# Head 3 of the first attention pass moved ahead of the stage boundary, with a new order of the second sequence's preparation

## The diff under test

FirstPass.EARLY goes from 3 to 4: the scores and maxima of head 3 are now issued at the end of the layers, and the last block begins with head 4. In that block:

- the turning of the first group's maxima and their negation stand first on TensorE and ScalarE;
- GpSimd splits the first group's maxima ahead of setting the frame of the values and the experts' constants, and it takes the two third parts over from VectorE;
- the second sequence's projections use the PSUM tiles o_t_quad and o_back, so scores_b is free for the second pass, whose first head waits no longer for the values and the first parts;
- the second pass follows the first at a distance (LAG) of 7 heads;
- the steps of the preparation are counted from FIRST = 4: the projection of q and k stands at step 7, behind the first head of the second pass, that of the values at step 8, the rest parts on VectorE at step 7 and the addition of the values' bias at step 10.

```diff
--- before.py
+++ after.py
@@ -178,7 +178,7 @@
     LAST, IN = range(2)

     GH = 4
-    EARLY = 3
+    EARLY = 4

     def __init__(self, sb, steps, env):
         self.env, self.X, self.S, self.mhalf, self.ident = env, env["X"], env["S"], env["mhalf"], env["ident"]
@@ -1084,8 +1084,9 @@
                             for s in range(3):
                                 first_pass.scores(pe, A_BANKS, 1, s)
                     if n == ITEMS + 5:
-                        for s in range(3):
-                            first_pass.scores(pe, A_BANKS, 2, s)
+                        for m in (2, 3):
+                            for s in range(3):
+                                first_pass.scores(pe, A_BANKS, m, s)
                     if n == ITEMS + 2:
                         pe.wait_ge(cin.w_ok.sem, 1)
                         cin.project(pe, 0)
@@ -1301,7 +1302,8 @@
                             first_pass.maxima(dve, A_BANKS, 1)
                     if n == ITEMS + 5:
                         cin.statistics(dve, cin.LAST, 1, 1, ffn.upd, ffn.upd.at(7))
-                        first_pass.maxima(dve, A_BANKS, 2)
+                        for m in (2, 3):
+                            first_pass.maxima(dve, A_BANKS, m)
                     if n == ITEMS + 2:
                         for part in (cin.rest_part, cin.third_part):
                             for k in range(2):
@@ -1334,7 +1336,7 @@
         QH, MG = 4, 4
         HEADS = NB * H2
         NQ, NU = HEADS // QH, HEADS // MG
-        LAG = MG + 4
+        LAG = MG + 3
         first_pass = env["first_pass"]
         MX, red = first_pass.MX, first_pass.red
         assert MG == first_pass.MG
@@ -1369,7 +1371,7 @@
                           [OX[:, :, :, :].rearrange("p i c w -> p (i c w)"), banks(A)[2]],
                           [a[0][:, :, :].rearrange("p h s -> p (h s)").bitcast(F32) for a in (QS, KS)])
             whole_tile = lambda a: a[:, :, :].rearrange("p t d -> p (t d)")
-            cin.open(1, OP[:, :], [OP[:, :], banks(B)[2]], banks(B)[1],
+            cin.open(1, OP[:, :], [OP[:, :], OX[:, :, :, :].rearrange("p i c w -> p (i c w)")], OP[:, :],
                      [whole_tile(moe.T[1]), whole_tile(moe.PO[1]), moe.AT[1][:, :], whole_tile(moe.U[1]), moe.UT[1][:, :]])


@@ -1407,15 +1409,16 @@
                 @block.gpsimd
                 def _(pool):
                     cin.power(pool, cin.IN, 1, 1)
-                    for u in range(2):
-                        last = pool.memset(VS[u][:, :, :, :], 0.0)
-                    last.then_inc(vs_zero.sem, 1)
-                    pool.wait_ge(vs_zero.sem, 1)
-                    for u in range(2):
-                        last = pool.memset(VS[u][:, :, :, D2:D2 + 1], 1.0)
-                    last.then_inc(vs_zero.sem, 1)
-                    pool.wait_ge(vs_zero.sem, 2)
-                    moe.set_constants(pool)
+
+                    def set_values_frame():
+                        for u in range(2):
+                            last = pool.memset(VS[u][:, :, :, :], 0.0)
+                        last.then_inc(vs_zero.sem, 1)
+                        pool.wait_ge(vs_zero.sem, 1)
+                        for u in range(2):
+                            last = pool.memset(VS[u][:, :, :, D2:D2 + 1], 1.0)
+                        last.then_inc(vs_zero.sem, 1)
+                        pool.wait_ge(vs_zero.sem, 2)

                     def split_maxima(u):

@@ -1455,6 +1458,12 @@
                         u, m = group_done(step), step - LAG
                         if u is not None:
                             split_maxima(u)
+                        if u == 0:
+                            set_values_frame()
+                            moe.set_constants(pool)
+                        if step == LAG:
+                            for k in range(2):
+                                cin.third_part(pool, 1, k)
                         if m >= 0:
                             cut_future(m)
                         if step == HEADS + 2:
@@ -1480,6 +1489,8 @@
                         pe.wait_ge(red.sem, red.at(u * MG + MG - 1))
                         if u >= 1:
                             pe.wait_ge(nm.sem, nm.at(u - 1))
+                        if u == 1:
+                            pe.wait_ge(cin.rest.sem, cin.rest.at(1))
                         turned = len([n for n in range(NQ) if turn_step(n) < step])
                         if turned:
                             pe.wait_ge(st.sem, st.at(turned - 1))
@@ -1506,6 +1517,8 @@
                             pe.wait_ge(vs.sem, vs.at(n))
                             if n >= 1:
                                 pe.wait_ge(os_.sem, os_.at(n - 1))
+                            else:
+                                pe.wait_ge(cin.vst.sem, cin.vst.at(1))
                         for j in pieces:
                             for c in range(QH):
                                 last = pe.matmul(OP[CW * c:CW * (c + 1), j * P:], VS[n % 2][:, j, c, :],
@@ -1528,15 +1541,12 @@
                     for step in STEPS:
                         u, m = group_done(step), step - LAG
                         for s in range(3):
+                            if u == 0 and s == 0:
+                                turn_maxima(u, step)
                             if step < HEADS:
                                 first_pass.scores(pe, banks(A), step, s)
-                            if u is not None and s == 2:
+                            if u is not None and u >= 1 and s == 2:
                                 turn_maxima(u, step)
-                            if m == 0 and s == 1:
-                                pe.wait_ge(cin.vst.sem, cin.vst.at(1))
-                            if m == 0 and s == 2:
-                                pe.wait_ge(cin.rest.sem, cin.rest.at(1))
-                                pe.wait_ge(cin.p1.sem, cin.p1.at(1))
                             if m >= 0:
                                 scores_less_maxima(m, s)
                         if step == FIRST:
@@ -1544,8 +1554,10 @@
                         if step == FIRST + 2:
                             cin.turn(pe, 1, 1)
                         if step == FIRST + 3:
+                            pe.wait_ge(nm.sem, nm.at(0))
                             cin.project(pe, 1)
                         if step == FIRST + 4:
+                            pe.wait_ge(cin.rest.sem, cin.rest.at(1, 1))
                             cin.project_values(pe, 1)
                         if m >= 0:
                             n, c = divmod(m, QH)
@@ -1629,6 +1641,7 @@
                         act.wait_ge(sc2.sem, sc2.at(m, s + 1))
                         act.activation(PT[n % 3][c][:, lo:hi], B[:, lo:hi], ACT.Exp).then_inc(ex.sem, 1)

+                    negate(0)
                     cin.normed(act, cin.IN, 1, 0)
                     cin.normed(act, cin.LAST, 1, 1)
                     cin.normed(act, cin.IN, 1, 1)
@@ -1706,11 +1719,10 @@
                         if step == FIRST + 1:
                             cin.add(dve, 1, 1)
                             cin.statistics_of_sum(dve, 1, 1)
-                        if step == FIRST + 5 - (FIRST > 0):
-                            for part in (cin.rest_part, cin.third_part):
-                                for k in range(2):
-                                    part(dve, 1, k)
-                        if step == FIRST + 6 - (FIRST > 0):
+                        if step == LAG:
+                            for k in range(2):
+                                cin.rest_part(dve, 1, k)
+                        if step == FIRST + 6:
                             cin.values(dve, 1)
                         if step < HEADS:
                             maxima(step)
```

## What the kernel has to compute

```python
x = x + _layernorm(_L0_attn_ref(_layernorm(x, axis=-1), L0_attn_filt), axis=-1)
x = x + _layernorm(_L0_ffn_ref(_layernorm(x, axis=-1), ...), axis=-1)
x = x + _layernorm(_L1_attn_ref(_layernorm(x, axis=-1), ...), axis=-1)
x = x + _layernorm(_L1_ffn_ref(_layernorm(x, axis=-1), ...), axis=-1)

def _L1_attn_ref(x, w_attn, b_attn, w_proj, b_proj):
    ...
    H = N_HEAD          # 16
    D = C // H          # 8
    qkv = x @ w_attn + b_attn
    ...
    attn = jnp.einsum('bhqd,bhkd->bhqk', q, k) * scale
    attn = jnp.where(mask, attn, jnp.float32(-jnp.inf))
    probs = jax.nn.softmax(attn, axis=-1)
    out = jnp.einsum('bhqk,bhkd->bhqd', probs, v)
    ...
    return out @ w_proj + b_proj
```

## Baseline

| | |
|---|---|
| time, median of 3 | 393.99 us (393.44 to 394.11) |
| the profiled execution: its own time, and the span of its slowest core | 396.46 us, 394.7 us |
| spans of the 8 cores | 389.8 to 394.7 us |
| busy: TensorE, VectorE, ScalarE, GpSimd | 322.2, 288.7, 239.4, 206.4 us |
| share of the chain that ended last: TensorE, VectorE, GpSimd, ScalarE | 26%, 7%, 2%, 1% |
| last stage, first matmul | 249.8 us from the span's start |
| DMA of a group's split maxima, from issue to landing | 1.5 to 1.8 us |

### One profiled run, no edit

How to read it: one execution, slowest core, us unless ns; L and a number is a source line. 1 busy time by engine, 2 the same in 40 slices (tenths; PEclk the granted TensorE clock), 3 DMA queues, 4 the chain that set the end, 5 groups by cost and what they waited for, 6 DMA issues and landing times. The chain is left out here.

```text
span 394.7 us, 8137 instructions; the slowest of 8 cores (389.8 to 394.7 us)
## 1 busy us (share of the span) xinstructions
PE 322.2 (82%) x2772; PEld 207.5 (53%) x2772; DVE 288.7 (73%) x788; ACT 239.4 (61%) x590; POOL 206.4 (52%) x301
## 2 busy tenths in 40 slices
PE   0546699989999899999986838579999998969990
PEld 0213367767666676667766536245554543635540
DVE  5548899968869687795946356888878845688686
ACT  4334588778867679676777721357766676243561
POOL 2228677945737566374703020338777675050564
PEclk9959899999999999999999987988999999976886
DMA  7424412511105536110110057033222000000001
GB/s 169 136 53 123 110 39 50 171 29 29 29 0 122 122 85 138 32 45 2 29 39 2 1 134 196 17 89 84 64 63 62 3 1 3 2 0 0 1 13 40
DMA packets 21654, 22.96 MB, mean 58 GB/s; under 512 B 6610, under 2 KB 17518, under 8 KB 21486
## 3 DMA queue, kind: packets, MB, share of 16 engines
q1 hardware_dynamic: 20302, 22.09, 22.6%
q10 hardware_dynamic: 544, 0.26, 0.2%
q0 software_dynamic: 768, 0.10, 0.1%
HBM read 11.70 MB, written 2.62 MB: 36 GB/s over the span
## 5 line engine op out<-in xcount | busy, mean ns | idle before, releaser
L1630 ACT ACTIVATE probs_t<-scores_b 128x512 f32<-128x512 f32 (+1 forms) x96 | 44.3, 522 | 19.9 <-PE scores_b L1499 19.4
L403 DVE TENSOR_REDUCE maxima<-scores_a 128x1 f32<-128x512 f32 (+1 forms) x116 | 48.3, 483 | 7.5 <-PE scores_a L395 7.2
L884 POOL TENSOR_TENSOR rnorm<-sumsq,mhalf 128x16 f32<-128x16 f32 x16 | 46.6, 2911 | 3.0 <-DVE sumsq L1271 1.2
L393 PE MATMUL scores_a<-k_stack,q_stack 128*128 128x512 bf16 (+1 forms) x116 | 32.8, 316 | 7.4 <-DVE maxima L403 4.6
L1124 ACT ACTIVATE o_t<-o_ps 128x512 f32<-128x512 f32 x16 | 9.6, 597 | 39.5 <-PE o_ps L924 39.5
L880 POOL TENSOR_TENSOR rot_a<-rot_a,rot_b 128x512 f32<-128x512 f32 x16 | 20.4, 1272 | 24.3 <-DVE rot_b L1261 24.3
L1499 PE MATMUL scores_b<-q_stack,k_stack 128*128 128x512 bf16 (+3 forms) x128 | 31.7, 306 | 1.2 <-DVE S L365 0.7
L853 POOL TENSOR_TENSOR rot_a<-rot_a,rot_b 128x512 f32<-128x512 f32 x16 | 20.3, 1270 | 21.7 <-DVE rot_b L1211 21.7
L395 PE MATMUL scores_a<-mk 128*128 128x128 bf16 x116 | 25.9, 227 | 0.0
L1451 POOL TENSOR_SCALAR_AFFINE_SELECT probs_t<-probs_t 128x384 f32<-128x384 f32 x64 | 24.2, 410 | 3.2 <-ACT probs_t L1630 3.0
L393 PEld LDWEIGHTS scores_a<-k_stack,q_stack 128*128 128x128 bf16 x116 | 11.5, 101 | 21.1 <-DVE maxima L403 15.9
(11 more groups left out here) (264 smaller groups left out, 960.3 us busy)
## 6 DMA issues: line engine op xcount, KB each, us to landing
vx<-v SPq DMA_DIRECT2D x32, 130.0 KB, 2.4
k_stack<-qk_split SPq DMA_DIRECT2D x8, 288.0 KB
q_stack<-qk_split SPq DMA_DIRECT2D x8, 288.0 KB
k_stack<-stack_zeros SPq DMA_DIRECT2D x2, 896.0 KB
q_stack<-stack_zeros SPq DMA_DIRECT2D x2, 896.0 KB
wq<-in_L_ffn_wqkv SPq DMA_DIRECT2D x2, 768.0 KB, 8.8
qk_split<-qk_parts SPq DMA_DIRECT2D x6, 256.0 KB, 3.9
w_routed<-in_L_ffn_Wr SPq DMA_DIRECT2D x1, 1024.0 KB, 7.4
```

Source lines behind the costliest of these rows:

```text
L393: pe.matmul(o, q[:, h, i * P:(i + 1) * P], k[:, h, 0:(i + 1) * P], start=True, stop=False, skip_group_check=True)
L403: last = dve.tensor_reduce(self.MX[m // self.MG % 2][:, m % self.MG, i:i + 1], self.tile(banks, i), AX, ALU.max)
L884: pool.tensor_tensor(rn[:, :], ss[:, :], mhalf[:, :], ALU.pow).then_inc(q["rn"].sem, 1)
L1630: act.activation(PT[n % 3][c][:, lo:hi], B[:, lo:hi], ACT.Exp).then_inc(ex.sem, 1)
```

## Expected

TensorE was taken to set the pace from about 270 us to the heads' end; 2.1 + 0.8 + 1.1 - 1.4, about 2.5 us of delay carried to the end, gave 396.3 us, between 393.4 and 398.4.

## On the chip

Run time went up by 2.3%.

The changed kernel takes 403.61 us (402.17 to 404.01) against 394.05 us before in the same runs; the ratio is 1.0229 (95% interval 1.0193 to 1.0265). The profiled execution took 402.17 us, its slowest core 400.4 us. A quotient of the medians given here differs from the ratio by up to 0.15 points.

A forecast was written before the change was run, and what follows sets the result against it.

The forecast's parts named there:

- the first mechanism: On TensorE the projection now stands behind the second pass's first head, so it starts near 262.5 us instead of 257.44.
- The block begins 1.7 us later, the power of the norm comes near 255.7 us, the split maxima land near 261.4: Last block's start: head 3's maxima (1.69 us) move ahead; GpSimd's power was at 253.49 us; last DMA goes out near 259.8.
- The projection, behind the first head, starts near 262.5 us: TensorE's program order: the second pass's first head gains about 2 us, but the projection behind it slips from 257.44 us.
- ScalarE loads the table near 267.2 and head 1 of the second pass starts near 269 us: Exponentials' table on ScalarE, before at 262.18 us; then 1.28 us plus a 0.6 us exponential; head 1 before at 266.84.
- The values' projection costs 1.1 us, one head of scores 0.8, VectorE's two third parts give 1.4 back, and part of the delay is hidden in the heads bound by maxima: At head 1 of the second pass: work still undone, less VectorE's saving, makes the loss about 2.5 us.
- The shorter distance appears only as a possible gain: Distance between the passes: with the freed VectorE it might bring TensorE's full pace forward by 2 us; no cost was booked.
- The delay is carried to the end: From about 270 us to the end of the heads TensorE sets the pace, so about 2.5 us stays lost.
- The way that was named for the other side: Parts finish early enough for TensorE's full pace to come 2 us earlier, giving 392.0 us; chance of faster 0.17.

## Afterwards

### Why the direction was right and the size was not

The prediction said 396.3 us, between 393.4 and 398.4; the kernel took 403.61 us, 2.29% more than before. The sign and the first mechanism, the projection behind the second pass's first head, held; the sum was nearly four times too small (about 2.5 us, where 9.6 were measured).

**The main cause** is the move of head 3 into the layers, with the steps of the preparation counted from the block's first head. With that undone alone the ratio fell from 1.0229 to 1.0075, about 6 of the 9.6 us. It acts in two ways. The block begins 1.6 us later (1.92 us instead of 0.33 after the end of head 2's maxima), and the preparation begins with it; with the projection in front and distance eight, putting head 3 back, and the first negation behind the norms, brought 1.1%. And the projection moves from step 6 to step 7, into the same step as the second pass's first head and behind it in TensorE's list, where it waits for a DMA that it doesn't need. Putting the projection in front, and nothing else, brought the first product with the values 6.2 us forward, of 7.0 lost, and the ratio down to 1.0134.

The shorter distance has a share in that collision, since it moved the second pass's first head from step 8 to step 7. The distance alone set back to eight, with head 3 ahead and the projection at its place, was not run. With the projection in front besides, it gave 1.0063, so it stays open how much of the 6 us would have come back that way as well.

**The second cause** is the distance of seven heads itself. Setting it to eight brought 0.7% with head 3 ahead and the projection first, and about 1.2% with head 3 back. The second figure compares two chips; in the medians of the eight cores the span ended 1.9 us earlier in the first case and 2.6 in the second, 0.5 and 0.65%. At seven, turning, negating, splitting and writing a group's maxima has to fit into three steps of about 2.2 us, and TensorE waits for the DMA, 2.0 to 3.1 us per core with head 3 back; at eight no core waited. The shares depend on the order in which things are undone and are not a sum of independent terms.

**The low clock** is a part of the delay. In the changed kernel the projection ran at a granted clock of 0.57 to 0.70 and the values' projection at 0.50. Idle matmuls put into TensorE's DMA wait kept the clock at 1.00 through the projection on two of the eight cores, and there the first exponential came 2.2 us earlier and the first product 2.4 to 3.1 us earlier than in the changed kernel. The order weighs more: with the projection in front the clock was still 0.50 to 0.54 while it ran, and 6.2 us came back.

Step by step, on the scale of the trace before (the changed kernel's profiled core ended head 2's maxima 1.6 us later, which is taken off here):

- *The block begins 1.7 us later, the power of the norm comes near 255.7 us, the split maxima land near 261.4.* Right to half a microsecond: the power came at 255.7, and the second pass's first head started at 261.9.
- *The projection, behind the first head, starts near 262.5 us.* Right in kind, 1.4 us short: it started at 263.9. The later pieces of head 7's own scores stood behind the same wait and were done between the first head's pieces, at half clock.
- *ScalarE loads the table near 267.2 and head 1 of the second pass starts near 269 us.* Short by 2.1 and 2.3 us: 269.4 and 271.3. The late start of the projection is 1.4 of that. The rest is the stretch from the projection to the table load, 5.41 us where 4.74 had been read off: the clock was 0.58 while the projection ran, where it had been 0.76 before. The prediction had no term for the clock.
- *The values' projection costs 1.1 us, one head of scores 0.8, VectorE's two third parts give 1.4 back, and part of the delay is hidden in the heads bound by maxima.* This step failed. The values' projection took 1.92 us, at a granted clock of 0.50; before, it had taken 1.11 us at 1.00:

```profile
260.59 1.11 PE L287 MATMUL scores_b<-w_attn,attn_out_t 128*128 128x128 f32 x8
```

No gain from the third parts can be seen in the changed kernel, since VectorE had no work to be held up: it stood idle for 7.8 us ahead of the first rest part, waiting for the projection and for scores that stood behind the DMA wait. That is read from the trace; no run moved the third parts alone. Between the exponentials of heads 1 and 2 of the second pass, counted from 0, the delay grew from 3.8 to 6.2 us instead of shrinking; with the projection in front, where the values' projection took 1.06 us at a clock of 1.00 on seven of the eight cores, the delay there was -0.3 and 0.1 us. A saving was booked on an engine that the delay itself had made idle. What one head of scores cost was not measured apart.

- *The shorter distance appears only as a possible gain.* This step failed too, by leaving out a cost, and TensorE's waits for the DMA are what it left out. The trace before showed the chain that the distance has to cover, here the first and last step of splitting the second group's maxima and its three DMA issues:

```profile
266.66 0.28 POOL L1426 CAST neg_max_parts<-neg_max 16x128 bf16<-16x128 f32 x1 [5.59 <-ACT neg_max L1622]
...
267.87 0.42 POOL L1432 TENSOR_TENSOR neg_max_parts<-neg_max_rest,neg_max_parts 16x128 bf16<-16x128 f32 x1
...
268.57 1.48 POOL L1436 DMA_DIRECT2D q_stack<-neg_max_parts  x3 [0.29 <-POOL neg_max_parts L1432]
```

That is 1.6 us of splitting, 1.5 of issuing and 1.5 to 1.8 to the landing, and the change takes a step of 2.2 us away from it.

- *The delay is carried to the end.* Right, and it grew on the way: 7.0 us at the first product with the values, 8.7 at the end of the last, 7.8 us at the end of the span.

The way that was named for the other side, TensorE's full pace 2 us earlier and 392 us, exists, but not with the shorter distance that was to help it. With head 3 back in the block the first product with the values came 2.3 us earlier than before, and at distance seven the waits for the DMA gave nearly all of it back. With distance eight and the projection first besides, the ratio was 0.9954 (0.9924 to 0.9983). So the rest of the change (the other banks, GpSimd's order and third parts, the first group's turn at the head of its step), together, is worth about half a per cent, as measured on one chip. Which of them brings it was not tried.

The Trainium skill's page "TensorE: Matmul & The Clock Gate", section "Step-by-step: what each phase is for", says that TensorE may pull weight loads ahead while the matmuls stay in program order. The trace agrees: the projection's input had been copied by 260.73 us, and its first matmul came at 265.55, after the first head's last piece at 265.34. The page "DMA: Bandwidth & Descriptors" of the Trainium skill, section "Anatomy of one DMA — SWDGE (gpsimd) path", puts the fixed part of a DMA at about 2.0 us, most of it spent after the bytes have moved; here 4 KB landed 1.5 to 1.6 us after issue in the median and up to 3.4 us after it in the changed kernel, so the measured times, below that figure and above it, decide, and the slow ones count for the distance as well.

### What to carry to other kernels

TensorE's list was worked off in order here: before an instruction moves in such a list, look for the wait that it then stands behind, and price the move by everything on other engines that needs its result, not by its own length. A head start that delays the start of the next stage is paid by all that begins there, and steps counted from a shifted origin move other work into new company. A distance in a pipeline has to cover the whole chain that it hides, to the slow end of its DMA, and time saved on an engine counts only if that engine still has work at that moment.

### What the runs showed that was not expected

The landing time of the same 4 KB DMA was 1.8 to 2.1 us at most on each core before, but 2.9 to 3.4 us at most at distance seven in the changed kernel, with the same 1.5 to 1.6 us in the median; at distance eight with the projection first it was 2.1 to 2.3 us. The difference lies mostly in one group, the fifth, the first of the second sequence: in the median of the cores its slowest DMA took 2.7 to 3.2 us in all four kernels at distance seven, and 1.6 us in the three at distance eight. What slows the slowest ones was not settled.
